# A store that the queue engine waits out before it refills the place and loads ahead

## The chip, the cores and the metric

The kernel runs on one core of a Trainium2 chip. A core has TensorE (PE in the profile, its weight loads PEld), VectorE (DVE), ScalarE (ACT), GpSimd (POOL) and SyncE (SP), and 16 DMA engines that move data between the off-chip memory and SBUF. The engines run side by side and wait for one another through semaphores. The metric is the device time of one execution in microseconds.

## The reference

The input x is (8, 200, 288, 128) float32. Each of the 8 batches has its own group normalisation over 32 groups of 4 channels, then each token goes through a soft lookup in a pattern table, and the result is added to x:

```python
pat_k = pattern @ Wk.T + bk
qry = jnp.einsum('bnld,ed->bnle', X, Wq) + bq          # X = group norm of x
weight = jnp.einsum('kd,bnld->bnlk', pat_k, qry) / temperature
weight = jax.nn.softmax(weight, axis=3)
return x + jnp.einsum('bnlk,kd->bnld', weight, pattern)
```

The mean and variance of a whole batch are needed before its first token can be worked on, so x is read once for the statistics and once more for the lookup, as far as it isn't still in SBUF.

## The kernel before

A batch (57,600 tokens) is 50 **chunks** of 1152 tokens, 576 KB each. A chunk is three **steps** of 3 tiles of 128 tokens, so a batch has 150 steps and the run 1200. In a step PE turns the chunk's tiles (`turn_x`, L473), multiplies them with the normalised query matrix (`logits`, L490), turns the shifted logits (`turn_logits`, L498) and mixes the patterns (`mix`, L505), each for another step of the pipeline: `turn_x(s)`, `logits(s-1)`, `turn_logits(s-3)`, `mix(s-4)`. DVE takes the maxima and, between them, the statistics of the next batch (`pair_stats`, L322); ACT empties PSUM; POOL adds the result to the chunk in place (L264) and counts `added`.

**Where the data lies.** `slab` holds six slabs of 5 chunks, `x_sb` holds 5 chunks (`XBUFS`). The statistics of batch b+1 are read from `slab`, ten slabs in turn, in five pairs. The last three slabs of a batch (15 chunks, `HELD`) stay there, and the lookup begins with them: these are the places a = 0 to 14 of a batch. The other 35 chunks (a = 15 to 49) are read again from memory into `x_sb`, and PE waits for each at L468 to L471 (`x_loaded`).

**The queue engine.** SP issues every load and store of x, in the order of its program. After the loads of the start it runs one turn for each chunk w = 50 b + a: it waits until POOL has added the chunk's last step, stores the chunk (L217), and then has up to two loads to issue. `load_ahead(b, a)` brings a chunk of a later slab for the statistics (L163); it has one only for a = 10 to 44, and none once the slabs of the last batch are in. `refill(w)` loads into the place that chunk w has left: for a < 15 a chunk of the next batch's slabs 3 to 5 (L163), else the chunk that PE needs five chunks later (L170). A refill may only be issued when the store of that place has landed, which `wait_stored(w)` waits for. Before the change the turn of w does this for the chunk before, w - 1. Pair p of the statistics comes due in DVE at about step 26.8 p of the batch; pair 2 (slabs 4 and 5) at about step 54, and the last of its chunks is the refill of a = 14.

So the turns with a = 10 to 44 have three transfers (one store, two loads) and the others two. There are 35 turns of three in batches 0 to 5, 20 in batch 6 (a = 10 to 29), and none in batch 7.

Of the kernel before, what the change touches and what calls it, by code (L numbers as in the profile page):

```python
# [19 lines left out]
CHUNKS = SLABS * SLAB_CHUNKS  # L20
# [20 lines left out]
def program(nc, x, pattern, Wq, bq, Wk, bk, out):  # L41
    B, H, W_, C = x.shape
# [16 lines left out]
    with ExitStack() as ctx:  # L59
# [78 lines left out]
        def wait_group(eng, done, g):  # L138
            if g >= 0:
                eng.wait_ge(done, g + 1)  # L140

        def input_chunk(a):

            return AGAIN + a if a < HELD else a - HELD

        def chunk_place(b, a):
            if a < HELD:
                return slab[:, (SLABS * b + HELD_FROM + a // SLAB_CHUNKS) % SLAB_BUFS, a % SLAB_CHUNKS, :]
            return x_sb[:, (a - HELD) % XBUFS, :]
# [9 lines left out]
        @block.sync  # L159
        def _(sp):  # L160
            def load_piece(b, j, i):
                buf = (SLABS * b + j) % SLAB_BUFS
                sp.dma_start(slab[:, buf, i, :],  # L163
                             x_chunks[b * CHUNKS + j * SLAB_CHUNKS + i]).then_inc(slab_loaded[buf], 16)

            def wait_pair(b, p):
                sp.wait_ge(pair_used, b * PAIRS + p + 1)

            def load_again(b, i):
                sp.dma_start(x_sb[:, i % XBUFS, :], x_chunks[b * CHUNKS + i]).then_inc(x_loaded[i % XBUFS], 16)  # L170

            def wait_stored(w):
                sp.wait_ge(out_stored[w % 2], (w // 2 + 1) * 16)

            for j in range(SLABS):
                if j >= SLAB_BUFS and j % 2 == 0:
                    wait_pair(0, (j - SLAB_BUFS) // 2)
                for i in range(SLAB_CHUNKS):
                    load_piece(0, j, i)
            for i in range(XBUFS):  # L180
                load_again(0, i)
            for j in range(3):
                if j != 1:
                    wait_pair(0, (j + SLABS - SLAB_BUFS) // 2)
                for i in range(SLAB_CHUNKS):
                    load_piece(1, j, i)

            def refill(w):

                b, a = divmod(w, CHUNKS)  # L190
                if a < HELD:
                    if b + 1 < B:
                        load_piece(b + 1, 3 + a // SLAB_CHUNKS, a % SLAB_CHUNKS)
                else:
                    nxt = a - HELD + XBUFS
                    if nxt < AGAIN:
                        load_again(b, nxt)
                    elif b + 1 < B:
                        load_again(b + 1, nxt - AGAIN)

            def load_ahead(b, a):

                at = a - 2 * SLAB_CHUNKS
                if at < 0 or at >= 7 * SLAB_CHUNKS:
                    return
                j, i = 6 + at // SLAB_CHUNKS, at % SLAB_CHUNKS
                to = b + 1 + j // SLABS
                if to >= B:
                    return
                if i == 0:  # L210
                    wait_pair(b + 1, (j - SLAB_BUFS) // 2)
                load_piece(to, j % SLABS, i)

            for w in range(B * CHUNKS):
                b, a = divmod(w, CHUNKS)
                wait_group(sp, added, w * GROUP_CHUNK + GROUP_CHUNK - 1)
                sp.dma_start(out_chunks[b * CHUNKS + input_chunk(a)],  # L217
                             chunk_place(b, a)).then_inc(out_stored[w % 2], 16)
                load_ahead(b, a)
                if w > 0:  # L220
                    wait_stored(w - 1)
                    refill(w - 1)
            wait_stored(B * CHUNKS - 1)

        @block.gpsimd
        def _(pool):
# [321 lines left out]
```

## Time and profile before

| | us |
|---|---|
| runs shown, median (lowest to highest) | 2606.86 (2602.36 to 3651.98) |
| the profiled execution | 2595.96 |
| its span on the core | 2594.3 |
| PE busy | 2434.8 (94%) |
| DVE busy | 2223.4 (86%) |
| ACT busy | 2068.4 (80%) |
| POOL busy | 1226.9 (47%) |
| DMA queue of SP, share of 16 engines | 70.2% |

TensorE's granted clock is 0.9 of full speed or more in all 40 slices of the page. The first 100 us are the loads and the statistics of batch 0, in which PE has almost nothing to do; from then on it works at 90% or more in every slice. Busy times of engines overlap, so they don't sum to the span.

### The profile page before, as it was taken

To read this page: it belongs to the slowest core of one execution; us is meant where nothing else is said; L and a number is where in the kernel's file an instruction comes from. 1 tells how busy PE (TensorE), PEld (TensorE's weight loads), DVE (VectorE), ACT (ScalarE), POOL (GpSimd) and SP (SyncE) were. 2 spreads that over 40 slices of the span, in tenths; PEclk is the share of its full clock that TensorE was granted. 3 is DMA by queue.
4 is the path that set the end of the run, shared out by engine and by line. 5 is a ranking of instruction groups with operands and counts; after the bars stand their busy time and mean duration, and the time that the engine had idled before them with its cause. 6 is when DMAs were issued, how large, how long until landed. Compare 5 with 4: busy or idle time off the path is not lost.

```text
span 2594.3 us, 72624 instructions
## 1 busy us (share of the span) xinstructions
PE 2434.8 (94%) x21672; PEld 2410.9 (93%) x21672; DVE 2223.4 (86%) x10958; ACT 2068.4 (80%) x6001; POOL 1226.9 (47%) x1241
## 2 busy tenths in 40 slices
PE   0499999999999999999999999999999999999998
PEld 0499999999999999999999999999999999999998
DVE  6898888988888888988889888898988988977776
ACT  0388888878888887888878888888888888888887
POOL 0144445544544445444455444544445544555454
PEclk9999999999999999999999999999999999999999
DMA  9767885777857887578875788668886687542554
GB/s 390 284 224 276 281 283 207 243 275 273 280 198 252 279 277 262 201 259 280 285 248 197 279 279 282 236 213 282 290 277 212 226 286 246 197 156 109 196 199 176
DMA packets 156622, 641.91 MB, mean 247 GB/s; under 512 B 17616, under 2 KB 18000, under 8 KB 156240
## 3 DMA queue, kind: packets, MB, share of 16 engines
q1 hardware_dynamic: 155520, 637.08, 70.2%
q8 instruction: 184, 3.01, 0.5%
q14 instruction: 198, 1.62, 0.2%
q10 hardware_dynamic: 720, 0.20, 0.0%
HBM read 401.28 MB, written 235.93 MB: 246 GB/s over the span
## 4 chain that ended last, share of the span: by engine, by line
PE 62%; DMA 20%; ACT 5%; POOL 5%; SPq 4%; DVE 2%; issue 2%; ACTq 0%; POOLq 0%; DVEq 0%
PE logit_ps L490 20%; PE mix_ps L505 20%; DMA x_sb<-in_x_dram 17%; PE xT_ps L473 11%; PE turn_ps L498 10%; POOL x_sb L264 4%; ACT y_sb L284 4%; SPq L163 3%; DMA slab<-in_x_dram 3%; ACT xT_sb L277 1%; DVE stats L322 1%; SPq L217 1%; DVE logit_ps L368 0%; DVE shift_sb L375 0%; POOL spread L239 0%
## 5 line engine op out<-in xcount | busy, mean ns | idle before, releaser
L264 POOL TENSOR_TENSOR x_sb<-x_sb,y_sb 128x384 f32<-128x384 f32 x840 | 841.8, 1003 | 878.2 <-ACT y_sb L284 877.5
L368 DVE CUSTOM_DVE_ANT_0 logit_ps<-logit_ps,bias_sb 128x128 f32<-128x128 f32 x3600 | 952.0, 320 | 280.5 <-PE logit_ps L490 266.7
L284 ACT ACTIVATE y_sb<-mix_ps,rsum 128x128 f32<-128x128 f32 x3600 | 1056.9, 366 | 50.4 <-DVE rsum L384 26.8
L490 PE MATMUL logit_ps<-M_sb,xT_sb 128*128 128x128 f32 x7200 | 1003.8, 276 | 8.2 <-DVE shift_sb L375 8.2
L505 PE MATMUL mix_ps<-pat_aug,prob_sb 128*128 128x129 f32 x7200 | 1001.8, 275 | 2.7 <-ACT prob_sb L291 2.7
L277 ACT ACTIVATE xT_sb<-xT_ps 128x384 f32<-128x384 f32 x1200 | 588.7, 491 | 465.2 <-PE xT_ps L473 449.6
L490 PEld LDWEIGHTS logit_ps<-M_sb,xT_sb 128*128 128x128 f32 x7200 | 899.8, 192 | 10.5 <-DVE shift_sb L375 10.1
L505 PEld LDWEIGHTS mix_ps<-pat_aug,prob_sb 128*128 128x128 f32 x7200 | 898.7, 192 | 4.8 <-ACT y_sb L284 4.0
L322 DVE BATCH_NORM_STATS2 stats<-slab 128x6 f32<-128x360 f32 x1280 | 659.0, 525 | 22.2 <-DMA slab<-in_x_dram 22.2
L375 DVE TENSOR_TENSOR shift_sb<-logit_ps,top 128x384 f32<-128x384 f32 x1200 | 653.0, 544 | 28.3 <-DVE top L368 0.9
L291 ACT ACTIVATE prob_sb<-turn_ps 128x384 f32<-128x384 f32 x1200 | 601.1, 501 | 2.0 <-PE turn_ps L498 1.2
L498 PE MATMUL turn_ps<-ident,shift_sb 128*128 128x128 f32 x3600 | 589.2, 273 | 0.0
L264 POOL TENSOR_TENSOR slab<-slab,y_sb 128x384 f32<-128x384 f32 x360 | 361.0, 1003 | 369.7 <-ACT y_sb L284 369.7
L368 DVE DVE_READ_ACCUMULATOR2_ANT top<- 128x1 f32 x3600 | 508.1, 141 | 0.0
L473 PE MATMUL xT_ps<-ident,x_sb 128*128 128x128 f32 x2520 | 418.4, 275 | 47.9 <-DMA x_sb<-in_x_dram 46.8
L498 PEld LDWEIGHTS turn_ps<-ident,shift_sb 128*128 128x128 f32 x3600 | 433.9, 141 | 0.0
L473 PEld LDWEIGHTS xT_ps<-ident,x_sb 128*128 128x128 f32 x2520 | 297.6, 141 | 65.8 <-DMA x_sb<-in_x_dram 64.2
L384 DVE RECIPROCAL rsum<-mix_ps 128x3 f32<-128x3 f32 x1200 | 204.9, 171 | 3.3 <-PE mix_ps L505 2.3
L473 PE MATMUL xT_ps<-ident,slab 128*128 128x128 f32 x1080 | 177.8, 274 | 0.5 <-DVE bias_sb L363 0.5
L473 PEld LDWEIGHTS xT_ps<-ident,slab 128*128 128x128 f32 x1080 | 131.1, 142 | 0.7 <-DVE bias_sb L363 0.7
L448 PE MATMUL logit_ps<-mean_sum,mean_w 128*128 128x32 f32 x16 | 2.8, 256 | 75.6 <-DVE mean_sum L338 75.6
L448 PEld LDWEIGHTS logit_ps<-mean_sum,mean_w 128*128 128x128 f32 x16 | 2.6, 206 | 75.9 <-issue 75.9
(43 smaller groups left out, 72.2 us busy)
## 6 DMA issues: line engine op xcount, KB each, us to landing
slab<-in_x_dram SPq DMA_DIRECT2D x400, 576.0 KB, 5.4
x_sb<-in_x_dram SPq DMA_DIRECT2D x280, 576.0 KB, 5.9
out_dram<-x_sb SPq DMA_DIRECT2D x280, 576.0 KB, 3.2
out_dram<-slab SPq DMA_DIRECT2D x120, 576.0 KB, 3.2
Wk_sb<-in_L_conv_Wk_dram ACTq DMA_DIRECT2D x1, 64.0 KB, 4.6
pat_aug<-in_L_conv_pattern_dram ACTq DMA_DIRECT2D x1, 64.0 KB, 5.7
Wq_sb<-in_L_conv_Wq_dram ACTq DMA_DIRECT2D x1, 64.0 KB, 6.9
bq_sb<-in_L_conv_bq_dram ACTq DMA_DIRECT2D x1, 0.5 KB, 9.0
```

Source lines behind the costliest of these rows:

```text
L264: pool.tensor_tensor(group_columns(g), group_columns(g), y_sb[:, g % RING, :], ALU.add).then_inc(added, 1)
L277: act.activation(xT_sb[:, g % RING, :], xT_ps[:, g % BANKS, 0:TILES * P], ACT.Copy).then_inc(x_cols, 1)
L284: last = act.activation(tile(y_sb, g % RING, t), tile(mix_ps, g % BANKS, t, C, W1), ACT.Copy, scale=rsum[:, g % RING, t:t + 1])
L291: act.activation(prob_sb[:, g % RING, :], turn_ps[:, g % BANKS, 0:TILES * P], ACT.Exp).then_inc(probs, 1)
L322: done = dve.bn_stats(stats[:, group, p, :], view[:, :, group, :])
L368: last = dve.tensor_tensor_reduce(own, own, bias_sb[:, :], 1.0, LOWEST, ALU.add, ALU.max, top[:, g % RING, t:t + 1])
L375: dve.tensor_tensor(shift_sb[:, g % RING, :].rearrange("p (t k) -> p t k", t=TILES), logit_ps[:, g % BANKS, 0:TILES * K].rearrange("p (t k ...
L384: dve.reciprocal(rsum[:, g % RING, :], sums).then_inc(recips, 1)
L473: last = pe.transpose(tile(xT_ps, g % BANKS, t), x_now[:, t * C:(t + 1) * C], ident[:, :])
L490: last = pe.matmul(tile(logit_ps, g % BANKS, t), tile(xT_sb, g % RING, t), M_sb[:, b % 2, :], start=True, stop=True)
L498: last = pe.transpose(tile(turn_ps, g % BANKS, t), tile(shift_sb, g % RING, t), ident[:, :])
L505: last = pe.matmul(tile(mix_ps, g % BANKS, t, W1, W1), tile(prob_sb, g % RING, t), pat_aug[:, :], start=True, stop=True)
```

## The change

In the turn of chunk w SP now waits for the store that it has just issued, refills the place of that same chunk, and issues the load for the statistics last. The wait behind the loop goes, since the last turn now has it.

```diff
@@ -216,11 +216,9 @@
                 wait_group(sp, added, w * GROUP_CHUNK + GROUP_CHUNK - 1)
                 sp.dma_start(out_chunks[b * CHUNKS + input_chunk(a)],
                              chunk_place(b, a)).then_inc(out_stored[w % 2], 16)
+                wait_stored(w)
+                refill(w)
                 load_ahead(b, a)
-                if w > 0:
-                    wait_stored(w - 1)
-                    refill(w - 1)
-            wait_stored(B * CHUNKS - 1)
```

On SP, in the turns of batch 0 with three transfers and a refill of `x_sb`, the order of issues before the change is this (L217 is the store, L163 the load for a slab, L170 the load of a chunk into `x_sb`):

```order
L217 DMA out_dram<-x_sb 128x1152
L163 DMA slab<-in_x_dram 128x1152
L170 DMA x_sb<-in_x_dram 128x1152
L217 DMA out_dram<-x_sb 128x1152
L163 DMA slab<-in_x_dram 128x1152
L170 DMA x_sb<-in_x_dram 128x1152
```

Each L170 here refills the place that the store of the turn before has emptied. In the changed kernel the same place of SP's program reads:

```order
L217 DMA out_dram<-x_sb 128x1152
L170 DMA x_sb<-in_x_dram 128x1152
L163 DMA slab<-in_x_dram 128x1152
L217 DMA out_dram<-x_sb 128x1152
L170 DMA x_sb<-in_x_dram 128x1152
L163 DMA slab<-in_x_dram 128x1152
```

Each L170 is now the refill of the place that the L217 just above it stores, so SP waits between the two; the load for the slab has moved behind it, ahead of the next store. No other engine's program changes.

## Rows read from the trace of the kernel before

**Rows 1.** Page: the span, and busy time of each engine.

```profile
span 2594.3 us, 72624 instructions
...
PE 2434.8 (94%) x21672; PEld 2410.9 (93%) x21672; DVE 2223.4 (86%) x10958; ACT 2068.4 (80%) x6001; POOL 1226.9 (47%) x1241
```

**Rows 2.** Page: the chain that ended last, by engine and by line.

```profile
PE 62%; DMA 20%; ACT 5%; POOL 5%; SPq 4%; DVE 2%; issue 2%; ACTq 0%; POOLq 0%; DVEq 0%
PE logit_ps L490 20%; PE mix_ps L505 20%; DMA x_sb<-in_x_dram 17%; PE xT_ps L473 11%; PE turn_ps L498 10%; POOL x_sb L264 4%; ACT y_sb L284 4%; SPq L163 3%; DMA slab<-in_x_dram 3%; ACT xT_sb L277 1%; DVE stats L322 1%; SPq L217 1%; DVE logit_ps L368 0%; DVE shift_sb L375 0%; POOL spread L239 0%
```

**Rows 3.** Waits: waiter, releaser, us in total, times, longest us.

```profile
PEld xT_ps L473 <- DMA x_sb<-in_x_dram: 64.2, 86, 2.0
PE xT_ps L473 <- DMA x_sb<-in_x_dram: 46.8, 67, 1.8
...
DVE stats L322 <- DMA slab<-in_x_dram: 22.2, 12, 3.2
```

**Rows 4.** Windows: stretch, length, busy (instructions) per engine, clock, DMA share, GB/s.

```profile
2400.00:2560.00 160.00, 160.00 (x1446) 160.00 (x1445) 120.28 (x643) 131.87 (x402) 80.20 (x80) 1.00 0.58 197
300.00:380.00 80.00, 77.96 (x691) 76.54 (x689) 71.66 (x356) 66.55 (x193) 38.82 (x39) 1.00 0.82 285
```

**Rows 5.** Timeline of SP, 706 to 738: start, us, engine, line, issue.

```profile
706.80 0.34 SPq L217 DMA_DIRECT2D out_dram<-x_sb  x1
707.19 0.43 SPq L163 DMA_DIRECT2D slab<-in_x_dram  x1
707.67 0.89 SPq L170 DMA_DIRECT2D x_sb<-in_x_dram  x1
711.98 0.34 SPq L217 DMA_DIRECT2D out_dram<-x_sb  x1
...
731.52 0.34 SPq L217 DMA_DIRECT2D out_dram<-x_sb  x1
```

**Rows 6.** Timeline of PE at 714, the idle time before it in brackets.

```profile
714.08 0.55 PE L473 MATMUL xT_ps<-ident,x_sb 128*128 128x128 f32 x3 [0.94 <-DMA x_sb<-in_x_dram]
```

**Rows 7.** Line L461, once per batch at its first step: first and last start.

```profile
L461 PE MATMUL logit_ps<-M_sb,neg_mean x16: 275/275/582, 98.8 to 2285.3; 128*128 128x128 f32 x16
```

**Rows 8.** Line L170, loads issued from 612 to 690: issue to landing.

```profile
DMA to landing us min/median/max: 5.3/6.1/7.7
```

**Rows 9.** DMA view, 0 to 0.9 us: the very first load; KB, us to landing.

```profile
slab<-in_x_dram SPq DMA_DIRECT2D x1, 576.0 KB, 4.4
```

**Rows 10.** Line L170, loads issued from 2190 to 2300: issue to landing.

```profile
DMA to landing us min/median/max: 4.3/4.8/6.1
```

**Rows 11.** Lines L170 at 232.9, then L217 at 238.0: issue to landing.

```profile
L170 SPq DMA_DIRECT2D x_sb<-in_x_dram x1: 895/895/895, 232.9 to 232.9; - x1
...
DMA to landing us min/median/max: 7.3/7.3/7.3
...
L217 SPq DMA_DIRECT2D out_dram<-x_sb x1: 344/344/344, 238.0 to 238.0; - x1
...
DMA to landing us min/median/max: 3.6/3.6/3.6
```

**Rows 12.** Lines L170 at 1956.8, then L217 at 1961.0: issue to landing.

```profile
L170 SPq DMA_DIRECT2D x_sb<-in_x_dram x1: 896/896/896, 1956.8 to 1956.8; - x1
...
DMA to landing us min/median/max: 7.1/7.1/7.1
...
L217 SPq DMA_DIRECT2D out_dram<-x_sb x1: 343/343/343, 1961.0 to 1961.0; - x1
...
DMA to landing us min/median/max: 4.4/4.4/4.4
```

**Rows 13.** Windows: a lone store's bytes, then those of a store and two loads.

```profile
116.50:118.00 1.50, 1.50 (x16) 1.50 (x15) 1.29 (x6) 1.37 (x5) 1.00 (x1) 1.00 0.97 393
...
226.50:232.25 5.75, 5.75 (x53) 5.59 (x52) 5.34 (x26) 4.73 (x14) 3.01 (x3) 1.00 0.90 307
```

**Rows 14.** Line L217, all stores from x_sb and slab: issue to landing.

```profile
DMA to landing us min/median/max: 2.8/3.2/5.3
```

## The prediction

> **What bounds the kernel now.** Read busy times first: PE 94%, no other engine over 86% [rows 1]. The pace of PE alone comes from a stretch of batch 7, where it is never idle: 1446 matmuls in 160 us, 18 to a step, so 1.992 us a step, 5.98 us a chunk and 298.8 us a batch [rows 4]. L461 runs once per batch, and its first and last start lie 2186.5 us apart for seven batches, 312.4 us each [rows 7]. So each of these batches loses 13.6 us, and the rest is the 100 us of the start and the tail. The waits say to whom: PE stands before `turn_x` for a load into `x_sb` 67 times, PEld 86 times, 64.2 us in total, never over 2.0 us at once; and DVE waits for slab chunks, 22.2 us [rows 3]. The chain of waits gives DMA 20%, most of it loads of `x_sb` [rows 2]. PE's speed is the bound, and a refill that comes about a microsecond late is the loss.
>
> How late, from one chunk. The store at 711.98 is the first with no L163 behind it, so it is a = 45, and the three that follow lead to a = 48 at 731.52 [rows 5]. PE took that chunk at 714.08 after 0.94 us of idling for its load [rows 6], which was issued at 707.67. So a chunk's store is issued 17.4 us after PE takes the chunk, and PE needs the place again 5 x 5.98 = 29.9 us after: 12.5 us for store and load. Before the change they take 6.0 (until the next store) + 0.9 (store and L163 issued) + 6.1 (median landing, [rows 8]) = 13.0 us. That is the half microsecond missing.
>
> **What the change removes.** The refill is issued when its own store lands, 3.2 us after it [rows 14], no longer at 6.9 us, and no store or other load stands ahead of it. It would land at 3.2 + 4.4 to 4.8 [rows 9, 10] = 8.0 us, with 12.5 allowed. If nothing else moved, all waits on `x_sb` and the slab wait would go: at least the 64 us of rows 3, at most 7 x 13.6 = 95 us [rows 4, 7]. I take 80.
>
> **What it adds.** SP now waits in each turn for its store, and behind that wait in SP's order stand the refill, the load for the slab and the next store. Before the change it waited for a store issued a turn earlier, long landed. So there is a closed loop: refill issued, load for the slab issued, next store issued, its data move behind the two loads, it lands, next refill issued. Call it R. It must be no longer than PE's 5.98 us, or SP sets the pace.
>
> The first turn of three: store at 0, refill at 3.2, L163 at 3.7, landing at about 3.2 + 4.4 + 1.5 = 9.1. The next store is issued at 6.0 with 3.1 us of load outstanding. What a store does then is in the trace: one issued at 238.0, with a load landing at 240.2, landed at 241.6; one at 1961.0, with a load landing at 1963.9, landed at 1965.4 [rows 11, 12]. It lands 1.4 and 1.5 us behind the load and takes 4.4 us in place of 3.2. So the store lands at about 10.6, not 9.2, and from then on the next store is always issued while its loads are under way.
>
> R from rows, in three ways:
> - Chain: first load 4.4 [rows 9], the second behind it 1.5 (576 KB at the 393 GB/s of rows 13), the store behind that 1.5 [rows 11, 12]: 7.4.
> - The same three transfers in the old order, from an empty queue: 0.9 + 6.1 = 7.0 [rows 5, 8], and the best of those 13 is 6.2, the worst 8.6. Their bytes take 5.75 us at 307 GB/s [rows 13].
> - Lower bound: the shortest store, 2.8 [rows 14], with two loads at full rate ahead of it, 3.0: 5.8. Upper bound: 4.8 for the load [rows 10] and the slower tails, 7.6 to 8.
>
> I take 7.2, between the first two. What speaks against the lower bound is that one store moves at 393 GB/s, while a store with two loads gets 307, and that no load lands under 4.3 [rows 10, 13]: loads seem to start slowly. But every load of rows 10 had a store ahead of it, so the refill alone may be quicker than any load seen; that is the open price.
>
> The Trainium skill ("DMA: Bandwidth & Descriptors", Anatomy of one DMA) gives about 2.0 us fixed plus bytes over 436 GB/s for a DMA (fitted on GpSimd's path). An estimate by it with one fixed cost for the loop is 2.0 + 4.06 = 6.06 us, which would leave the full gain almost whole. The trace disagrees on loads (4.3 at least, against 3.4).
>
> **The sum.** In a batch with 35 turns of three, the store of a = 10 is ready at 10 x 5.98 + 17.4 = 77.2 us, its refill goes at 80.4, the refill of a = 44 goes 34 R later, lands after 4.4, and PE takes the last chunk, 6.0: 90.8 + 34 R, where this is over 298.8. With R = 7.2 that is 335.6, 23.2 us over the 312.4 of now; six batches (0 to 5) make 139 us. The other 15 turns have a loop of two transfers, near 5.2 us (0.4 + 4.8, [rows 5, 10]), under 5.98, so SP catches up there, and PE runs the first 15 chunks from the slabs. Batch 6 has 20 turns of three: its refill of a = 29 goes at 80.4 + 19 x 7.2 = 217.2 and lands at 221.6, where PE alone would want the chunk at 34 x 5.98 = 203.2; 18.4 us late, against about 20/35 x 13.6 = 8 now: 11 us. Batch 7 is as before. Together 150 us. On the profiled execution's 2596 that is 2746; the median of the runs shown is 11 us above that execution, so **2757**.
>
> Costs taken as nothing: the load for the slab goes 3 us later, but for pair 3 its last chunk (a = 19) is stored near step 66 and wanted at step 80, 28 us later. DVE's wait for the refill of a = 14 grows to 80.4 + 4 x 7.2 + 4.4 = 113.6 against about 107.6 (step 54), some 6 us, but SP is behind by then and the stores that PE's stall delays are not yet its turn; only if SP were idle there would this be added. The wait dropped behind the loop is the last store's, as before.
>
> **The rivals.**
> - *The loop fits (R up to about 6.1; 0.12).* The refill just comes early. 2596 - 80 = 2516, on the medians 2527. For: the bound of 5.8, and the skill's estimate. Against: the stores of rows 11 and 12, and 307 GB/s.
> - *The loop is a little over PE's pace (R 6.1 to 6.75; 0.20).* SP sets the pace but loses about what the waits lose now; break-even is (312.4 - 90.8) / 34 = 6.52. R = 6.3 gives 2607 - 51 = 2556, R = 6.6 gives 2623. For: bursts as short as 6.2 in rows 8.
> - *Forecast, SP's loop at 6.75 to 7.7 sets the pace (0.62).* 2659 to 2870.
> - *The loop is longer still (over 7.7; 0.06)*, if also the turns of two exceed 5.98 and SP never catches up: R = 8 gives 2607 + 302 + 26 = 2935.
>
> That the change does nothing isn't open: SP's order is another.
>
> **Range and chances.** A measurement of this kernel can tell about 2% (52 us) from no change; in R that is 6.29 to 6.75. Faster by more: 0.14 (the first rival and the quick end of the second). Within: 0.17. Slower: 0.69. The range that leaves out 2 in 10 is 2580 to 2870; the forecast's own is 2660 to 2870.
>
> **What would show it.** In the profile after: the median landing of stores rises from 3.2 to about 5 in turns of three; SP issues a store 1.4 us after its refill, with no wait for POOL; refills lie R = 7.2 us apart for a = 10 to 44, and PE waits for `x_sb` nearly each chunk, some 1.2 us (7.2 - 5.98), over 200 us in total; stores in the waits of SP as releasers; GB/s in such a stretch falls from 285 to 1.77 MB / 7.2 = 246; the stretch of batch 7 stays as it is, and L461 starts 336 us apart. TensorE's granted clock stays at the 2.4 GHz level of now (1.00 in rows 4) with waits that short. Wrong if refills lie 6.0 us apart and the waits on `x_sb` are gone: then a load without a store ahead lands near 3 us, and the step "first load 4.4" is the one that failed.

## The result, and the profile after

The changed kernel takes 2982.18 us at the median (2969.23 to 2993.54) against 2604.61 us: 1.146 times the time before, interval 1.139 to 1.153. The forecast was slower, 2757 us, with a range to 2870; it came out 112 us above the range. One of the four runs of the kernel before took 3651.98 us, and the ratio leaves it out. The profiled execution took 2988.31 us.

The page of the changed kernel: the span, the busy times, the chain that ended last (by engine, by line) and SP's DMA issues with the median time to landing:

```profile
span 2986.7 us, 72624 instructions
...
PE 2523.8 (85%) x21672; PEld 2484.8 (83%) x21672; DVE 2231.4 (75%) x10958; ACT 2061.6 (69%) x6001; POOL 1226.1 (41%) x1241
...
DMA 53%; PE 37%; SPq 5%; ACT 2%; DVE 1%; issue 1%; POOL 1%; POOLq 0%; ACTq 0%; DVEq 0%
DMA out_dram<-x_sb 42%; PE logit_ps L488 12%; PE mix_ps L503 12%; PE xT_ps L471 6%; PE turn_ps L496 6%; DMA out_dram<-slab 6%; DMA x_sb<-in_x_dram 4%; SPq L163 4%; SPq L170 2%; DMA slab<-in_x_dram 1%; ACT y_sb L282 1%; DVE stats L320 1%; POOL x_sb L262 1%; ACT xT_sb L275 0%; POOL slab L262 0%
...
slab<-in_x_dram SPq DMA_DIRECT2D x400, 576.0 KB, 5.9
x_sb<-in_x_dram SPq DMA_DIRECT2D x280, 576.0 KB, 4.3
out_dram<-x_sb SPq DMA_DIRECT2D x280, 576.0 KB, 6.8
```

In [rows 2] the chain was PE's, with loads of x_sb as its second part. Now 48% of it are stores (42% from x_sb, 6% from slab), which were in none of the larger parts before. A load into x_sb lands in 4.3 us, sooner than before (5.9 on the page); a store from x_sb takes 6.8 us instead of 3.2. The waits, first of PE and DVE, as in [rows 3] (waiter, releaser, us in total, times, longest):

```profile
PEld xT_ps L471 <- DMA x_sb<-in_x_dram: 318.1, 176, 4.1
PE xT_ps L471 <- DMA x_sb<-in_x_dram: 284.3, 172, 3.9
...
DVE stats L320 <- DMA slab<-in_x_dram: 92.9, 14, 17.5
```

and of SP, the queue's own:

```profile
SPq L170 <- DMA out_dram<-x_sb: 1710.0, 275, 8.4
SPq L163 <- DMA out_dram<-slab: 559.3, 105, 7.9
SPq L140 <- POOL slab L262: 75.2, 14, 5.6
SPq L217 <- POOL slab L262: 62.4, 31, 25.3
SPq L217 <- POOL x_sb L262: 25.5, 45, 2.8
SPq L140 <- POOL x_sb L262: 22.4, 5, 5.6
```

In the kernel before, the same view begins:

```profile
SPq L217 <- POOL x_sb L264: 1283.9, 275, 7.2
SPq L217 <- POOL slab L264: 536.2, 107, 25.3
```

Before the change SP mostly waited for POOL to finish a chunk. Now it waits 2269 us for its own stores and 186 us for POOL, and nearly all of the latter lies in the first turns of batch 0 and in batch 7: in batches 1 to 6 the result is ready when SP comes round, but for two turns with some 0.3 us each. SP's timeline (start, us, line), over three turns of three:

```profile
622.60 0.33 SPq L170 DMA_DIRECT2D x_sb<-in_x_dram  x1
622.97 0.43 SPq L163 DMA_DIRECT2D slab<-in_x_dram  x1
623.45 0.43 SPq L217 DMA_DIRECT2D out_dram<-x_sb  x1
630.78 0.33 SPq L170 DMA_DIRECT2D x_sb<-in_x_dram  x1
631.15 0.43 SPq L163 DMA_DIRECT2D slab<-in_x_dram  x1
631.63 0.43 SPq L217 DMA_DIRECT2D out_dram<-x_sb  x1
640.26 0.33 SPq L170 DMA_DIRECT2D x_sb<-in_x_dram  x1
```

The three issues stand together, the store 0.85 us after the refill, and then SP waits 6.9 and 8.2 us for that store. A longer row of such turns, batch 2, from line L170 (min, median, max of the issue in ns, first and last start):

```profile
L170 SPq DMA_DIRECT2D x_sb<-in_x_dram x28: 327/328/328, 982.7 to 1195.2; - x28
```

That is 27 turns in 212.5 us, 7.87 us each. Over the 195 turns of three whose refill goes into `x_sb`, the way from refill to the next store's landing is 7.79 us at the median and 8.00 us in the mean. L459, the line that is L461 in [rows 7]:

```profile
L459 PE MATMUL logit_ps<-M_sb,neg_mean x16: 275/275/582, 98.2 to 2677.7; 128*128 128x128 f32 x16
```

2579.5 us for seven batches, 368.5 us each against 312.4.

### The profile page after: what moved, and what is told of

The parts are those of the page before. It is cut to its first block, busy times and chain, and to the rows that moved or that the text cites. A ratio compares the mean times of both kernels' runs of the same rounds, so it can differ in the third digit from the quotient of the medians.

```text
span 2986.7 us, 72624 instructions
## 1 busy us (share of the span) xinstructions
PE 2523.8 (85%) x21672; PEld 2484.8 (83%) x21672; DVE 2231.4 (75%) x10958; ACT 2061.6 (69%) x6001; POOL 1226.1 (41%) x1241
## 4 chain that ended last, share of the span: by engine, by line
DMA 53%; PE 37%; SPq 5%; ACT 2%; DVE 1%; issue 1%; POOL 1%; POOLq 0%; ACTq 0%; DVEq 0%
DMA out_dram<-x_sb 42%; PE logit_ps L488 12%; PE mix_ps L503 12%; PE xT_ps L471 6%; PE turn_ps L496 6%; DMA out_dram<-slab 6%; DMA x_sb<-in_x_dram 4%; SPq L163 4%; SPq L170 2%; DMA slab<-in_x_dram 1%; ACT y_sb L282 1%; DVE stats L320 1%; POOL x_sb L262 1%; ACT xT_sb L275 0%; POOL slab L262 0%
## 5 line engine op out<-in xcount | busy, mean ns | idle before, releaser
L488 PE MATMUL logit_ps<-M_sb,xT_sb 128*128 128x128 f32 x7200 | 1031.1, 281 | 77.1 <-DVE shift_sb L373 77.1
L503 PE MATMUL mix_ps<-pat_aug,prob_sb 128*128 128x129 f32 x7200 | 1024.3, 279 | 1.1 <-ACT prob_sb L289 1.1
L488 PEld LDWEIGHTS logit_ps<-M_sb,xT_sb 128*128 128x128 f32 x7200 | 926.8, 197 | 79.4 <-DVE shift_sb L373 79.1
L503 PEld LDWEIGHTS mix_ps<-pat_aug,prob_sb 128*128 128x128 f32 x7200 | 922.8, 196 | 1.9 <-ACT y_sb L282 1.1
L471 PE MATMUL xT_ps<-ident,x_sb 128*128 128x128 f32 x2520 | 435.3, 283 | 284.6 <-DMA x_sb<-in_x_dram 284.3
L496 PE MATMUL turn_ps<-ident,shift_sb 128*128 128x128 f32 x3600 | 603.9, 278 | 0.0
L366 DVE DVE_READ_ACCUMULATOR2_ANT top<- 128x1 f32 x3600 | 515.3, 143 | 0.0
L496 PEld LDWEIGHTS turn_ps<-ident,shift_sb 128*128 128x128 f32 x3600 | 446.4, 145 | 0.0
```

The costliest lines, as they stand in the source:

```text
L366: last = dve.tensor_tensor_reduce(own, own, bias_sb[:, :], 1.0, LOWEST, ALU.add, ALU.max, top[:, g % RING, t:t + 1])
L471: last = pe.transpose(tile(xT_ps, g % BANKS, t), x_now[:, t * C:(t + 1) * C], ident[:, :])
L488: last = pe.matmul(tile(logit_ps, g % BANKS, t), tile(xT_sb, g % RING, t), M_sb[:, b % 2, :], start=True, stop=True)
L496: last = pe.transpose(tile(turn_ps, g % BANKS, t), tile(shift_sb, g % RING, t), ident[:, :])
L503: last = pe.matmul(tile(mix_ps, g % BANKS, t, W1, W1), tile(prob_sb, g % RING, t), pat_aug[:, :], start=True, stop=True)
```

## The experiments

Each ratio is to the kernel before on the same chip. The runs come from five chips, on which that kernel's median lay between 2592.6 and 2604.6 us, so differences in us between two kernels are good to some 10 us. The theory under test is the **loop**: in the changed kernel SP waits for a store that stands behind two loads that SP could only issue after the store before it, and the length of that loop, longer than PE's 5.98 us, is the pace.

### Which part of the change costs: the order or the wait

Order only. The wait stays for the store of w - 1 (against the kernel before):

```diff
-                load_ahead(b, a)
                 if w > 0:
                     wait_stored(w - 1)
                     refill(w - 1)
+                load_ahead(b, a)
```

> Only the order of the two loads is changed: store of w, wait for the store of w - 1 (long landed), refill of w - 1, then the load for the slab. Loop theory (SP's closed loop of store, wait, two loads costs the time): no wait is added, so no loss; the refill goes 0.5 us earlier and has one load less ahead of it, so part of the 64 us of waits on x_sb goes: 2540 to 2600 us. Order rival (the load for the statistics comes too late behind the refill and starves VectorE, which stops PE): over 2750 us, with DVE waiting for slab chunks more than 90 us in total, as after the change.

2520.9 us, ratio 0.973 (0.971 to 0.975). No loss, and a gain beyond what was expected. Its waits:

```profile
DVE stats L322 <- DMA slab<-in_x_dram: 11.6, 12, 3.3
PEld xT_ps L473 <- DMA x_sb<-in_x_dram: 8.2, 11, 1.9
```

The refill goes 0.5 us earlier, and it lands in 4.9 us instead of 6.1 [rows 8] in the same stretch (612 to 690), since the other load is now behind it. Together 1.7 us, where half a microsecond was missing. The starving of DVE that the rival needed isn't there.

Wait only, the loads in their old order (this edit and the next are against the changed kernel):

```diff
                 wait_stored(w)
-                refill(w)
                 load_ahead(b, a)
+                refill(w)
```

> The wait for the own store stays directly behind the store, but the load for the slab is issued ahead of the refill, as before the change. Loop theory: the loop still has store, two loads, next store in it, 7.7 to 8.0 us a turn of three: 2960 to 3050 us, a little over the changed kernel, since the refill also lands 1.5 to 2 us later. Order rival: back near the kernel before, 2600 to 2700 us.

3001.0 us, ratio 1.158 (1.156 to 1.160). The wait alone makes the whole loss; the order gives about 1% of the time back (1.146 against 1.158).

Wait behind the load ahead:

```diff
+                load_ahead(b, a)
                 wait_stored(w)
                 refill(w)
-                load_ahead(b, a)
```

> Store, load for the slab, then the wait for that store, then the refill. Loop theory: only the refill stands behind the wait, the next store has 1 to 1.5 us of load outstanding and lands in 3.2 to 3.4 us; the refill goes at 3.3 us in place of 6.9 us and lands near 7.3 us, against 12.5 allowed: the waits on x_sb go, 2520 to 2560 us, faster than the kernel before. Rival (waiting for the own store, or a refill that early, costs time by itself through contention): 2700 us or more.

2553.0 us, ratio 0.984 (0.982 to 0.987): the same early wait and early refill cost nothing once only one load stands between a wait and the next store. The time is as expected, but the state of the queue isn't:

```profile
606.08 0.33 SPq L170 DMA_DIRECT2D x_sb<-in_x_dram  x1
606.45 0.43 SPq L217 DMA_DIRECT2D out_dram<-x_sb  x1
606.92 0.43 SPq L163 DMA_DIRECT2D slab<-in_x_dram  x1
612.40 0.33 SPq L170 DMA_DIRECT2D x_sb<-in_x_dram  x1
```

SP is behind here too: the store follows the refill by 0.37 us (this is SP's timeline, as above), and the stores of 612 to 690 land in 5.6 us, not 3.2 to 3.4. This loop of refill and store, with the load ahead behind both, is 6.05 us long at the median and 6.16 in the mean of the 230 turns of three, so near to PE's 5.98 that little is lost: 23 us of PEld waits remain, against 8 in the order-only kernel. That is the likely reason why it doesn't reach that kernel's time; no run tests it apart.

### A pace, or a refill that is too late

Seven places in x_sb instead of five (`XBUFS = 7`), in the kernel before and in the changed one. This gives every refill 12 us more.

> The kernel before with 7 places in x_sb in place of 5: a refill has 12 us more. Both theories: the 64 us of waits on x_sb go, the slab wait near step 54 stays: 2515 to 2545 us.

2525.7 us, ratio 0.974 (0.973 to 0.976).

> The changed kernel with 7 places in x_sb. Loop theory: the pace is set by how often SP gets round, not by how late one refill is, so more places help only by one delay per batch (two turns of 2 us each, and the slack at the start of a stage): 2930 to 2985 us. Rival (each refill is a fixed time too late, as in the kernel before, only more): 12 us more of slack per refill would take nearly all waits away, under 2650 us.

2978.9 us, ratio 1.149 (1.147 to 1.152). The same 12 us that heal the kernel before don't shorten the changed one. They only move its waits: PEld's for `x_sb` fall from 318 to 222 us, and DVE's for slab chunks rise from 93 to 177 us.

```profile
PEld xT_ps L471 <- DMA x_sb<-in_x_dram: 222.3, 120, 4.3
...
DVE stats L320 <- DMA slab<-in_x_dram: 176.8, 18, 17.4
```

Its L170 over the same stretch:

```profile
L170 SPq DMA_DIRECT2D x_sb<-in_x_dram x27: 327/328/328, 979.8 to 1191.4; - x27
```

26 turns in 211.6 us are 8.1 us each, whatever the number of places.

### Taking the store out of SP's queue

ScalarE issues the stores on its own DMA queue; SP still waits for each (L217 goes from SP; ACT, once per chunk):

```diff
+                w, k = divmod(s - MIX_LAG - 1 - RING - (GROUP_CHUNK - 1), GROUP_CHUNK)
+                if w >= 0 and k == 0:
+                    store(w)
```

> The changed kernel, but ScalarE issues the stores on its own DMA queue, about a step after the add; SP waits for each, refills and loads ahead as after the change (25 store semaphores in place of 2). Loop theory: a store is then neither issued behind SP's wait nor queued behind both loads, so the loop is open: 2520 to 2600 us. Rival (store and loads slow each other whatever queue they stand in, and SP still waits for each store): the loop of SP, store landed to store landed, stays at 7 us or more, 2750 us or more.

2769.0 us, ratio 1.067 (1.064 to 1.071): 213 us better than the changed kernel, but far over what was expected, and within the rival's region. The expectation left out how late these stores go. In this trace ACT issues a store from `x_sb` 4.7 us after POOL's last add at the median, where SP did it at once in the kernel before; it then lands in 3.8 us and the refill in 4.1. Together that is 12.6 us, where the prediction's count allows 12.5 for store and load, and PEld waits for 84 refills, 164 us in total. Hence the same with 7 places:

> Stores on ScalarE's queue, a step after the add, and 7 places in x_sb. With 5 places this took 2769 us, more than the loop theory gave. Loop theory: SP is only waiting for stores there (1658 + 621 us), never behind, so its loop is open and what is left is slack: the store goes 2 to 3 us later than from SP, and 12 us more of slack take it away: 2510 to 2560 us. Rival (each store, wait, load, load round of SP takes its time whatever queue the store is in): as with 7 places in the changed kernel, no gain worth naming, over 2740 us.

2549.2 us, ratio 0.981 (0.980 to 0.983). Here 12 us of slack are worth 220 us, where with the stores in SP's queue they were worth nothing. The stretch 600 to 700 (length, busy per engine, granted clock, DMA share, GB/s) shows PE without a gap, and more bytes moved per second than any other of these kernels moves in that stretch:

```profile
600.00:700.00 100.00, 100.00 (x904) 100.00 (x903) 90.39 (x451) 86.88 (x251) 52.39 (x54) 1.00 0.85 299
```

SP waits for each of its stores in this kernel as well. So the waiting is not the cause by itself; it is the waiting together with the next store standing behind it, in SP's program and in its queue. Which of the two places counts for how much this run doesn't separate.

### What of the loop depends on bytes

The load ahead brings only the first quarter of its chunk:

```diff
-                load_piece(to, j % SLABS, i)
+                load_piece(to, j % SLABS, i, CHUNK_T * C // 4)
```

> The changed kernel, but the load ahead brings only the first quarter of its chunk (144 KB), so the statistics and the lookup from slabs are partly of old data and the output is not the reference's. Loop theory: the loop of a turn of three falls from 8.0 us by most of what the second load costs over the loop of two (5.8 us without computation, 6.1 to 6.5 with it), to about 6.5 us: 2600 to 2660 us. If the price were the fixed cost of issuing and landing a third transfer in the loop: over 2850 us.

2596.4 us, ratio 1.001 (0.998 to 1.003), 4 us below what was expected. This kernel leaves out three quarters of the data ahead, so only its time means something. A third transfer is still issued and landed in each turn, so it is the 432 KB, not the fixed cost of a transfer, that makes 386 us.

### The transfers by themselves

Two kernels in which only SP works, moving chunks of 576 KB; each ran once. The second has phases of 20 rounds, each round from an empty queue and waited for in full.

> No computation at all: only SP moves chunks of 576 KB (the output is not the sum; chunks are stored as loaded, some not at all). Phases: A, turns of store, wait, load, load; B, turns of store, wait, load; C, two loads from an empty queue; D, store, load, load from an empty queue; E, load, load, store from an empty queue. If the slow start of loads (250 GB/s over their first 3.5 us in the changed kernel, a loop of 7.7 us at the median) is the queue's own, the loop of A is 7.5 to 7.9 us here too, and E and D differ by about 0.5 us. If the work of the engines slows the loads, the loop of A is 7.2 us or less and the rates are near 400 GB/s from the start.

The closed loop of the changed kernel (phase A), SP's timeline without any computation:

```profile
142.60 0.43 SPq L165 DMA_DIRECT2D out_dram<-slab  x1
150.44 0.81 SPq L162 DMA_DIRECT2D slab<-in_x_dram  x2
151.28 0.43 SPq L165 DMA_DIRECT2D out_dram<-slab  x1
158.39 0.81 SPq L162 DMA_DIRECT2D slab<-in_x_dram  x2
159.23 0.43 SPq L165 DMA_DIRECT2D out_dram<-slab  x1
```

7.95 us between those two refills. Over the 56 such turns of the phase it is 7.73 us in the mean (7.36 to 8.68), against 8.00 in the full kernel. So the loop is the queue's own, and the work of the engines adds some 0.3 us to its mean. The loop of store and one load (phase B) is 6.0 us. From an empty queue, load, load, store (E) takes 7.8 us and store, load, load (D) 6.8; half a microsecond had been expected between them.

> No computation, only SP's transfers of 576 KB (the output is not the sum). Twelve phases of 20 rounds, each from an empty queue and waited for in full, L a load and S a store: L, S, LS, SL, LL, LSL, SLL, LLS, LL then S once the first load has landed, LLL, SSS, SS. If loads and stores slow each other, LL and SS are near 5.1 and 4.5 us, LLL and SSS add 1.5 us, but LLS is near 7.6 and SLL near 6.9, and LS and SL are near 5.6 and 5.2. If it were only a slow start of loads, LLL would be near 8 us as well.

In the table L is a load and S a store, in the order of issue; the mean of 20 rounds.

| round | us | round | us |
|---|---|---|---|
| L | 3.65 | S | 2.81 |
| L S | 5.98 | S L | 4.98 |
| L L | 5.20 | L L L | 6.95 |
| S L L | 6.70 | L S L | 7.52 |
| L L S | **7.74** | S S S | 5.74 |
| L L, then S once the first L has landed | **6.71** | S S | 4.25 |

The rows of the stores in S L L, in L L S and in the held-back form, in this order (line L165, first and last start of 20; and issue to landing):

```profile
L165 SPq DMA_DIRECT2D out_dram<-slab x20: 343/343/344, 649.2 to 776.5; - x20
...
DMA to landing us min/median/max: 3.2/3.2/3.2
...
L165 SPq DMA_DIRECT2D out_dram<-slab x20: 427/432/433, 784.1 to 931.2; - x20
...
DMA to landing us min/median/max: 6.6/6.8/7.5
...
L165 SPq DMA_DIRECT2D out_dram<-slab x20: 343/343/344, 941.6 to 1069.4; - x20
...
DMA to landing us min/median/max: 2.8/2.8/4.2
```

19 rounds take 127.3, 147.1 and 127.8 us. The same three transfers take 1.0 us longer when the store is queued behind two unfinished loads than when it goes first, or when it is issued only 3.7 us into the round. So it is not a slow start of loads: L L L is 6.95. The delay is in the loads ahead of the store. In L L S they land 4.2 and 6.3 us after the first issue (medians of 20 rounds), in L L 3.8 and 5.2. Line L162, all loads of L L S and then of L L, each from its own issue:

```profile
DMA to landing us min/median/max: 4.0/5.0/6.5
...
DMA to landing us min/median/max: 3.3/4.2/5.1
```

A store behind loads that have hardly begun makes the round longer (L S 5.98 against S L 4.98).

### A wait that makes the changed kernel faster

If so, another wait should shorten the loop: the store waits until the refill of the turn before has landed.

```diff
+                if a > HELD:
+                    wait_refill(b, a - 1 - HELD + XBUFS)
                 sp.dma_start(out_chunks[b * CHUNKS + input_chunk(a)],
```

> The changed kernel with one more wait on SP: in turns a = 16 to 49 the store is issued only when the refill of the turn before has landed in x_sb (4 us after its issue) in place of 0.85 us after it. Without computation two loads and a store took 7.74 us in a round when the store was queued at once, and 6.71 us when it was held back until the first load had landed. If a store queued behind unfinished loads slows them, the loop of these turns gets about 1 us shorter in some 190 turns of three: 2780 to 2850 us against 2982, faster by an added wait. If the loop is only a sum of latencies and bytes, a wait can't shorten it: 2980 us or more.

2894.9 us, ratio 1.110 (1.106 to 1.113): 87 us faster than the changed kernel by an added wait, though about half of what was expected. SP's timeline:

```profile
647.34 0.33 SPq L170 DMA_DIRECT2D x_sb<-in_x_dram  x1
647.72 0.43 SPq L163 DMA_DIRECT2D slab<-in_x_dram  x1
651.28 0.34 SPq L224 DMA_DIRECT2D out_dram<-x_sb  x1
654.71 0.33 SPq L170 DMA_DIRECT2D x_sb<-in_x_dram  x1
```

The refill lands 3.9 us after its issue, and the store, issued then, takes 3.4 us: 7.37 us a turn, and 13 turns from 617.3 to 712.9 have 7.35 us each. The expectation took the gain of the empty queue, 1.0 us, and 190 turns; 87 us are 0.46 us for each of them. Two things in the trace go with that. Over all 195 turns of three with the new wait, the loop is 7.32 us in the mean against 8.00, which is 0.7 less and not 1.0. And the wait also holds back the stores that follow the lone refill of `x_sb` in a turn of two, where the loop grows: 6.85 us in the mean of 80 such turns, against 6.15.

### The version that beats both

The order-only kernel with seven places:

> The order-only kernel (2521 us, with 8 us of PEld waits on x_sb left) with 7 places. If the rest is slack, those 8 us go and the slab wait near step 54 stays: 2508 to 2520 us. If more loads in flight cost anything: 2521 us or more.

2515.8 us, ratio 0.968 (0.966 to 0.969), the fastest here. The waits on x_sb are gone; what is left of the two is this:

```profile
DVE stats L322 <- DMA slab<-in_x_dram: 10.0, 12, 2.4
```

So all that the early refill was to bring is had by the order, with the wait left where it was.

## Why the prediction was wrong in size and right in kind

**What bounded the kernel before: right.** Refills half a microsecond late. A refill 1.7 us earlier (order only) took 8.2 us of PEld waits for 64.2 and gave 2521 us, close to the 2527 that the first rival had for the full gain. Seven places, which only add slack, gave 2526.

**The closed loop as the new pace: right, and shown.** The wait alone makes the loss, slack doesn't touch it, and opening the loop (load ahead before the wait, or stores from another queue with enough places) ends it. SP issues the next store 0.85 us after the refill, and stores are what SP waits for.

**The step that failed is R = 7.2, the size of the loop.** It measured 7.79 at the median and 8.00 in the mean. Term by term of its chain (4.4 + 1.5 + 1.5), over the same 195 turns: first load 4.25 in the mean, the second behind it 2.19, the store behind that 1.57. The middle term was mis-sized, by 0.7 us. It was taken from one lone store's 393 GB/s [rows 13], and a load alone behind a load is in fact that quick (L L is 1.55 us over L), but not with a store queued behind both: by themselves 2.0 us lie between the two landings of L L S, and 1.4 in L L. Why the store does that, no run shows. The second way to R, "the same three transfers in the old order" (7.0), held S L L and L L S to be equal; by themselves they are 6.70 and 7.74. Taking 7.2 instead of the chain's own 7.4 did the rest. The last term held, though one reading beside it is off: of the two stores behind a load one took 4.4 us and the other 3.6 [rows 11]. In the sum, 0.8 us more in 34 and 19 turns is 0.8 x (34 x 6 + 19) = 178 us.

**The turns of two were the second miss.** Their loop was put at 5.2 us from S L in the old kernel; in the new one it is L S (5.98 without computation; here 5.98 at the median and 6.12 in the mean of the 150 turns of two), no shorter than PE's 5.98. The 15 turns between the stretches of three, of which the first still has two loads ahead of its store, take 6.24 us each in the mean. So SP doesn't catch up in them. With R = 8.0 the formula gives 90.8 + 34 x 8.0 = 362.8 us a batch, and batches 0 to 5 took 372.3 in the mean: 9.5 us more, 57 us in six. 150 + 178 + 57 = 385 us, against 392 between the two profiled executions. This case, with neither loop under PE's pace, was the last rival, with 0.06; its price of 2935 left out what the turns of two add.

**Against the short loop** (5.8 us): a load alone does take 3.65 us, less than the 4.4 assumed, but three transfers in a loop don't come near 5.8: L L S is 7.74. The Trainium skill's page "DMA: Bandwidth & Descriptors" (Anatomy of one DMA) gives, by an estimate from its figures for GpSimd's path, 3.35 us for one such transfer and 6.06 for three with one fixed cost; the first is near the measured load, the second isn't near the 7.74.

**The signs named for the profile.** Right: stores as SP's releasers, the store right behind its loads (0.85 us after the refill, where 1.4 was said), PE waiting for x_sb over 200 us in total (284), batch 7 as before. Off: the landing of stores (6.8, not 5), the refills' distance (8.0 in the mean, not 7.2), the bytes moved (211 GB/s from 600 to 700, not 246), L461's batch (368.5, not 336), and the clock. The forecast kept TensorE's granted clock at the 2.4 GHz level, but it was 0.965 in the mean. Around the turn shown above it reads (same columns as before):

```profile
622.60:626.60 4.00, 1.31 (x12) 1.11 (x11) 2.25 (x12) 1.49 (x5) 1.19 (x2) 1.00 0.70 189
626.60:629.50 2.90, 2.81 (x16) 2.81 (x17) 1.25 (x8) 1.75 (x5) 0.83 (x1) 0.65 0.94 349
629.50:630.78 1.28, 1.28 (x7) 1.28 (x7) 0.63 (x2) 0.00 (x0) 0.17 (x1) 0.50 0.06 14
```

In the first of these stretches, with a wait for a refill in it, PE was busy for 1.31 of 4.0 us, and then the clock fell to 0.50, the 1.2 GHz level. PE's busy time grew by 89 us over the run. What this cost was not tried apart; since SP hardly waits for a finished chunk in batches 1 to 6, little of it can have reached the end. The stall of DVE near step 54, put at 6 us, reached 17.5 us at its longest; the same argument holds for it, and no run separates it either.

## What to carry to other kernels

Before a wait is moved to sit directly behind what it waits for, write down what the same queue still has to issue, and follow it once round: wait, loads, next store, wait. That closed loop must be shorter than the compute pace; buffers don't help a loop, they only help lateness, so a run with two more places tells the two apart, as it did here (2526 against 2979 us). And look first for the cheap half of the idea: here the order of two loads gave all of the gain and the wait gave all of the loss.

## What was not expected of the hardware

- The order of the same transfers in one queue changes their total: by themselves S L is 4.98 us and L S 5.98, S L L 6.70 and L L S 7.74 (576 KB each). Holding the store back until the first load has landed gives the 1.0 us back, and in the full kernel this added wait was worth 87 us. Why the order matters isn't shown.
- A load by itself takes 3.65 us and a store 2.81 us, while no load in the kernel before landed in less than 4.28 us (4.3 in [rows 10]). Most of these had a store ahead of them, but the very first, with nothing ahead and other loads behind, took 4.4 us too [rows 9]; why isn't shown.
- TensorE's granted clock fell to 0.50 with waits of up to 3.9 us in PE's way, where waits of up to 2.0 us [rows 3] had left it at 1.00 [rows 4].
